# Gated delta: the next quad's large matmuls stand inside the sets of 64 small products

## The edit

In the levels, one large matmul is now issued after the first 32 of the 64 products of each set, through a function passed to `y` and `x`. Four are left between sets (after `y(1)`, `x(1)`, `y(3)`, `y(4)`), besides `turn_v` after `x(2)`. Nothing is added or removed.

```diff
-                    def y(l):
+                    def y(l, amid):
                         pe.wait_ge(s.inv_ready, quad * (LM + 1) + l)
                         pe.wait_ge(s.off_ready, quad * LM + l)
                         if l == 1:
                             pe.wait_ge(s.a_ready, n4 + GB)
                         for n in range(SYS):
+                            if n == SYS // 2:
+                                amid()
                             o = slice(S * n, S * n + S)
                             for r in BLOCKS:
                                 last = pe.matmul(bank[3][r, o], off[r, l % 2, o], ic[r, o], start=True, stop=True,
                                                  tile_position=(r.start, r.start))
                         last.then_inc(s.y_ready, 1)
...
-                    def x(l):
+                    def x(l, amid):
...
                         for n in range(SYS):
+                            if n == SYS // 2:
+                                amid()
...
-                    y(1), tile(2, 0), x(1), tile(2, 1), gate(0, 0)
+                    y(1, lambda: tile(2, 0)), tile(2, 1), x(1, lambda: gate(0, 0)), gate(0, 1)
                     if last_quad:
                         pe_cum(pe)
-                    y(2), gate(0, 1), x(2), gate(1, 0), gate(1, 1), turn_v()
-                    y(3), tile(3, 0), x(3), tile(3, 1), gate(2, 0)
-                    y(4), gate(2, 1), x(4), gate(3, 0), gate(3, 1)
+                    y(2, lambda: gate(1, 0)), x(2, lambda: gate(1, 1)), turn_v()
+                    y(3, lambda: tile(3, 0)), tile(3, 1), x(3, lambda: gate(2, 0))
+                    y(4, lambda: gate(2, 1)), gate(3, 0), x(4, lambda: gate(3, 1))
                     y_pairs(), tile(4, 0), x_pairs(), tile(4, 1), tile(5, 0)
```

## What the kernel has to compute

```python
qkv = silu(causal_depthwise_conv(x @ qkv_w.T, conv_w))       # 4 taps; 4 key/value heads, repeated 4 times
q, k = l2norm(q) * DK ** -0.5, l2norm(k)
alpha, beta = exp(log_sigmoid(x @ gk_w.T) / 16), sigmoid(x @ b_w.T)
def step(S, (q_t, k_t, v_t, a_t, b_t)):
    S = S * a_t
    delta = (v_t - k_t @ S) * b_t
    S = S + outer(k_t, delta)
    return S, q_t @ S
o = rms_norm(scan(step, ...)) * out_norm_w * silu(x @ g_w.T)
y = o @ o_w.T
```

## Where the time went without the edit

| | |
|---|---|
| median of 3 runs | 4688.72 us (4684.4 to 4695.53) |
| profiled execution | 4682.29 us, span 4680.1 us |
| PE busy | 3747.2 us (80%) |
| PE weight load busy | 2426.2 us (52%) |
| VectorE busy | 2746.6 us (59%) |
| ScalarE busy | 1750.3 us (37%) |
| GpSimd busy | 853.1 us (18%) |
| mean granted TensorE clock | 0.876 |

### One profiled run, no edit

One profiled execution on the slowest core, in us unless ns is written; L12 is line 12 of the kernel. 1 busy time (PEld: TensorE's weight loads), 2 busy tenths in 40 slices (PEclk: granted clock), 3 DMA queues, 4 the chain that ended last, 5 costly groups with the idle time before them and its releaser, 6 DMA issues. The chain is left out here.

```text
span 4680.1 us, 87071 instructions
## 1 busy us (share of the span) xinstructions
PE 3747.2 (80%) x35812; PEld 2426.2 (52%) x35812; DVE 2746.6 (59%) x5604; ACT 1750.3 (37%) x2978; POOL 853.1 (18%) x789
## 2 busy tenths in 40 slices
PE   7876887786988877579888788788888487978887
PEld 4543445454455444346656656556556354545555
DVE  6776755677244555531566566656556466766754
ACT  4433333343223333222343434334334244444432
POOL 2210000000024343200121111112112032322310
PEclk9986888897988886689899899899898699999988
DMA  1000000001010000100100000000000200000000
GB/s 56 0 31 11 0 12 0 28 4 45 0 55 0 0 27 0 63 0 0 42 2 3 2 3 2 2 3 2 2 3 2 102 1 0 0 0 0 0 0 18
DMA packets 15528, 61.33 MB, mean 13 GB/s; under 512 B 544, under 2 KB 11296, under 8 KB 13600
## 3 DMA queue, kind: packets, MB, share of 16 engines
q1 hardware_dynamic: 15264, 57.37, 3.2%
HBM read 55.27 MB, written 2.10 MB: 12 GB/s over the span
## 5 line engine op out<-in xcount | busy, mean ns | idle before, releaser
L2766 PE MATMUL bank<-l_xnT,weights_odd 128*128 128x512 f32 x512 | 247.9, 632 | 15.8 <-ACT l_qk_heads L2890 8.4
L1531 POOL TENSOR_TENSOR l_q_rotated<-l_q_rotated,l_q_rotation_part 128x512 f32<-128x512 f32 x32 | 40.0, 1272 | 1159.3 <-DVE l_q_rotation_part L1494 1158.7
L2851 POOL TENSOR_TENSOR l_halves_swapped<-l_halves_swapped,constants 128x512 f32<-128x512 f32 x128 | 147.7, 1154 | 388.8 <-ACT l_halves_swapped L2883 388.8
L354 POOL TENSOR_TENSOR l_att_probs<-l_att_probs,l_att_max 128x512 f32<-128x512 f32 x128 | 133.2, 1041 | 399.7 <-DVE l_att_max L326 399.7
L281 PEld LDWEIGHTS bank<-constants,l_att_probs 128*128 128x128 f32 x832 | 96.4, 144 | 180.3 <-ACT l_att_probs L380 85.2
L281 PE MATMUL bank<-constants,l_att_probs 128*128 128x128 f32 x832 | 136.4, 288 | 61.6 <-DVE l_att_probs L312 38.9
L380 ACT ACTIVATE l_att_probs<-l_att_probs 128x512 f32<-128x512 f32 x208 | 131.4, 632 | 145.1 <-POOL l_att_probs L354 108.4
L2538 ACT COPY l_off_diag_y_then_z<-bank 128x512 f32<-128x512 f32 x80 | 46.9, 586 | 365.9 <-PE bank L2271 300.4
L370 ACT COPY l_att_probsT<-bank 128x512 f32<-128x512 f32 x208 | 120.8, 581 | 150.5 <-PE bank L281 149.9
L2766 PEld LDWEIGHTS bank<-l_xnT,weights_odd 128*128 128x128 f32 x512 | 100.1, 203 | 137.5 <-issue 105.3
L2439 DVE TENSOR_TENSOR l_invT_blocks<-l_invT_blocks,bank 128x512 f32<-128x512 f32 x64 | 44.0, 688 | 215.8 <-PE bank L2282 215.8
(11 more groups left out here) (474 smaller groups left out, 9497.9 us busy)
## 6 DMA issues: line engine op xcount, KB each, us to landing
weights_odd<-in_weights_dram SPq DMA_DIRECT2D x1, 7314.0 KB, 20.4
weights_odd<-in_weights_dram SPq DMA_DIRECT2D x1, 7248.5 KB, 19.8
weights_even<-in_weights_dram SPq DMA_DIRECT2D x1, 4618.0 KB, 13.8
weights_even<-in_weights_dram SPq DMA_DIRECT2D x1, 4608.0 KB, 13.6
weights_odd<-in_ctx_dram SPq DMA_DIRECT2D x2, 2048.0 KB, 11.9
weights_even<-in_weights_dram SPq DMA_DIRECT2D x1, 3468.0 KB, 10.8
weights_even<-in_weights_dram SPq DMA_DIRECT2D x1, 3072.0 KB, 10.3
weights_odd<-in_weights_dram SPq DMA_DIRECT2D x1, 2132.0 KB, 8.6
```

What stands on the lines that cost most here:

```text
L354: pool.tensor_tensor(v, v, self.mx[:, u % R, :].unsqueeze(2).broadcast_to([P, 4, P]), ALU.subtract).then_inc(s.shifted, 1)
L2766: last = pe.matmul(out, a, b, start=(k == 0), stop=(k == KC - 1))
L2851: pool.tensor_tensor(by_seq(sw[:, n % 2, :]), by_seq(sw[:, n % 2, :]), table("rope128_sin"), ALU.mult).then_inc(s.rot_sin, 1)
```

## Timing with the edit

The edit cost 1.3% of the run time.

The changed kernel takes 4749.83 us (median of 4, 4733.85 to 4762.69), the kernel before 4688.55 us (median of 4): a ratio of 1.0128, 95% interval 1.0094 to 1.0161. That is slower, as forecast, but by 61 us where 29 us were forecast, and outside the range. The profiled execution took 4746.44 us at a mean granted clock of 0.869 (0.876 before).

What follows compares the result with a forecast made beforehand. The prediction took TensorE to be on the path in the levels. Open joints of 103 us less 78 us of issue stops made 25 us longer, plus a few for extra changes: 4718 us, range 4692 to 4745.

Steps and rivals of the forecast that it cites:

- The side: Whole kernel: slower after the change, chance 0.72; faster 0.13, within 0.2% 0.15.
- open joints: In the levels, pauses between sets that no large matmul covers any more: 6.4 us a quad, 103 us in all.
- issue stops: TensorE's stops inside x and y sets, read as evenly paced instruction delivery: nearly all of 78 us would vanish.
- a few more for the extra changes between small and large matmuls: In the levels, more alternation of small and large matmuls: a few us on top of the net 25 us.
- The strongest way to be wrong: Stops react to long unbroken bursts and half of the open joints was off the path: 52 - 78, about 4663 us.

## Looking back

### Why the prediction named the right side and half the size

**The main cause.** The change made the kernel 61 us slower, and about two thirds of that is TensorE's clock in stages that the change doesn't touch. Moving the large matmuls into the sets leaves TensorE idle for 1.53 us at each of the two joints that follow the x sets of levels 3 and 4. Behind them the granted clock falls from 1.00 to 0.50: in 15 of the 16 quads it lies at 0.50 over the z products, which apply the finished inverse (4 quads before), and 24 records of them take 4.29 to 5.47 us instead of 2.92 us; in six quads it falls already at y_pairs, the first products after the levels. The stretches from y_pairs to z and from z to the transposing of the output grew by 24 and 18 us over the 16 quads. With matmuls that nobody uses put into these two joints alone, the ratio to the kernel before went from 1.0128 to 1.0037 (1.0024 to 1.0049) and those stretches returned to 13.35 and 14.25 us a quad (13.21 and 14.28 before, 14.71 and 15.41 with the change). Filling the joints of level 2 alone won nothing (1.0147, 1.0119 to 1.0176).

**The side was right in good part by luck.** Of the 29 us forecast, 25 us were open joints less issue stops, and this difference came out near zero. The time was lost to a term that the prediction had put at a few us and to one that it didn't have.

**Right: the issue stops were a matter of delivery, and they vanished.** The prediction said that instructions arrive at an even pace, that the change can't speed this up, and that nearly all of the 78 us of stops would go. The trace before bears out the delivery: each of the 83 stops in the y and x sets ended 1.20 to 1.59 us after a packet of 16,384 bytes had landed on the instruction queue, and 67 of the 82 next stops came within 4 of 256 or 512 records (matmuls and weight loads) later. In the changed kernel the stops came to 2.9 us. The open joints are not the only reason: with the large matmul ahead of each set instead of inside it, 23.5 us of stops were left, although TensorE idled longer in the levels (7.30 us a quad). Total idle time in the levels stayed the same at full clock, 5.38 us a quad before and 5.27 us after: stops were traded for waits, about one for one.

The profile counts 220 packets and 3.60 MB on the instruction queue, 16.4 KB each. The Trainium skill, "Runtime: NRT & Kernel Launch", section "Instruction fetch mechanics", says that engines refill instructions in 16 KiB blocks and that the cost of crossing a block is mostly hidden. The size agrees with the packets; the second half doesn't hold where small products run in sets, with 78 us of stops in the kernel before.

**Wrong by a fifth: the open joints.** The prediction summed the pauses between sets that no large matmul covers any more to 6.4 us a quad, 103 us. They measured 0.48, 0.68, 0.95, 1.53 and 1.53 us in a typical quad, together 5.17 us, or 83 us. It had read the way through VectorE from x to the next y at 1.80 us and that through ScalarE from y to x at 0.94 us, and both too long: in the kernel before, the next set also waited for the large matmuls in front of it. This one ended at 2632.95, after the next y set had started at 2632.88:

```profile
2631.93 1.02 PE L2218 MATMUL bank<-weights_odd,l_xnT 128*128 128x512 f32 x2
```

So 1.80 us and 0.94 us were upper bounds; where nothing covers them, TensorE idled for 1.53 and 0.68 us. The sum of 103 - 78 = 25 us, nearly the whole effect forecast, came out near zero.

**Mis-sized: "a few more for the extra changes between small and large matmuls".** That term is 22 us. At full clock the same small products take 11.49 us a quad instead of 11.09 us, the same large matmuls 12.69 us instead of 11.76 us and the rest 0.84 us instead of 0.68 us; 1.49 us less the 0.11 us of idle time is 1.4 us, times 16. Two large matmuls in a row take 1.92 us to the next start, two alone 1.06 us each. With half of the levels changed, the large matmuls measured 12.34 and 12.17 us, in between, as the number of changes is (21, between 16 and 26). That the alternation itself is the cause is argued from these sizes; no run changed it alone. With the late joints filled the clock is back and a ratio of 1.0037 remains, 15 us on 4705.69 us; with all joints filled 1.0042, 19 us. That fits this term, but the filling itself adds work, so it is no separate proof.

**The step that failed: the sum stopped at the end of the levels.** Only idle time inside the levels was added up, besides the few us for changes; everything behind was taken to keep its length, at nothing and without a reason, and there the kernel lost 42 us. The stops before the change were spread over the y and x sets, at most 1.8 us each; idle time averaged 4.94 us a quad over all quads. After the change it is about the same (5.26 us), but two pieces of 1.53 us now stand at the last two joints, the second right ahead of the stages that follow. What goes with the loss of clock is where the idle time lies, not its sum. With only levels 3 and 4 changed the kernel lost 1.79% (1.26 to 2.31), at least about as much as with the whole change (0.94 to 1.61); with only levels 1 and 2 changed it lost 0.21%, although TensorE idled longer in its levels (5.51 us a quad) than with the whole change.

**The strongest way to be wrong didn't happen.** A reading in which long bursts cause the stops would have given 4663 us. With unbroken sets and the large matmul ahead of each, 23.5 us of stops appeared, not 70, and the ratio was 1.0291. That run also has a new wait of 17.1 us, so it speaks against the reading only by the stops.

**What stays open.** That the two late joints cause the fall is shown by filling them. How the chip weighs them, and why pauses of similar length before the change, stops of up to 1.8 us, didn't have the same effect in most quads, isn't shown by these runs.

### What to carry to other kernels

When small matmuls stop for instructions, a large matmul among them takes up that time, but check first what it covered where it stood: here it hid the turn through VectorE and ScalarE, and the idle time merely changed its name. Count changes between small and large matmuls as work, about 1.4 us / 10 = 0.14 us each here. Then look past the stage that you edit: read the granted clock of the stages behind it, in every repetition and not in one alone, since in these runs the place of the idle time, and not its sum, went with whether they ran at full speed.

### What the runs showed that was not expected

- Every stop for instructions in the sets, 83 before and 12 after, ended 1.2 to 1.6 us after a 16,384-byte packet had landed on the instruction queue, and the stops cost 78 us before.
- Useless work can pay. Two unused matmuls of 256 columns in each of two joints a quad, 64 in all, moved the ratio from 1.0128 to 1.0037.
- Half of a harmful change can cost as much as all of it: 1.0179 (1.0126 to 1.0231) for levels 3 and 4 alone, 1.0128 (1.0094 to 1.0161) for all four.
- Pauses of 1.53 us, two within 8 us with TensorE otherwise busy, were followed by a stretch at 0.50 that began 12.7 to 13.3 us after the second one in ten quads, and 0.8 to 2.1 us after it in six, with TensorE idle for 0.3 us at most in between.
